# Layer rounds of a graph network on one core: the one-hot compares in another shape, and three loads at other units of a lap

## The chip, the cores and the metric

One core of one Trainium2 chip runs the whole kernel. The metric is the device time of one execution in microseconds. Before the change it is 7810.91 us, the median of 3 runs (7801.71 to 7812.89).

## What is computed

A graph of N = 6250 nodes with 64 features and E = 200000 edges sorted by destination, with 16 attributes per edge. Three message layers, then one softmax aggregation, with a layer norm and a residual around each:

```python
h = jnp.maximum(_layernorm(x, axis=-1), 0.0)
for l in range(3):
    m = relu(concat([h[dst], h[src], edge_attr]) @ msg_w[l] + msg_b[l])
    agg = segment_sum(m, dst)
    h = relu(concat([h, agg]) @ upd_w[l] + upd_b[l])
x = x + h
h = jnp.maximum(_layernorm(x, axis=-1), 0.0)
msg = relu(h[src]) + 1e-7
w = softmax of msg * t over the edges of one dst
x = x + relu((segment_sum(msg * w, dst) + h) @ W1 + b1) @ W2 + b2
```

## The kernel before

**Rounds, turns, laps, units.** The edges are gone through four times: three layer rounds (`round_edges` on each engine) and one closing round (the softmax). A round has 14 turns of 14 units; a turn is two laps of 7 units. A unit is 512 edges of the first half of the edge list and 512 of the second, 1024 edges side by side. So a round is 28 laps or 196 units, and the three layer rounds are 84 laps.

**Two ways to the source rows.** Of the 7 units of a lap, units 0 to 5 get the rows `table[src]` by indirect DMA from GpSimd: `fetch` issues 8 gathers of 128 rows each (L531, tile `G`), 48 per lap, 1344 per round. The indices lie in `idx` (one buffer for each lap of a turn), loaded by SP (`load_idx`, L396). A ring of 12 slots `G` lets GpSimd run ahead of the readers. The seventh unit, `dense(j)`, has no gathers: TensorE picks its rows out of the node table with one-hot matmuls. For that, VectorE compares the unit's 1024 source numbers with the 49 columns of the table. `spread` (L1062) makes `away`, the source number less the partition's first node, as int16, from the int32 rows `near` that SP loads to all partitions (L404); `hot` (L1070) compares `away` with a column number a and writes 1024 bf16 to one of 14 slots `oh`; `pick` (L803) multiplies the slot with three bf16 pieces of the table, 6 matmuls. The 49 compares and picks of a lap are spread out, 7 to each unit, and `spread` for the next lap stands at unit 4.

**Order of work in a layer round.** Each engine runs its own list in order; they meet at semaphores only.

- SP, for each unit j: the attributes `At` (L433), then `V`, the rows of the destination side (L437, two DMAs of 128 KB), both into two buffers, after the unit two before has left them. Ahead of these, at unit 1 of a lap, it loads for the next lap the segment flags `keep` (two DMAs of 224 KB to 64 partitions each), `idx` (24 KB) and `near` (512 KB):

```python
if j % LAP == 1:
    sp.wait_ge(s_ready, freed(w, 2))
    load_keep(i * LAPS + (q + 1), 1 - q)
    sp.wait_ge(b_ready, freed(w, 2))
    load_idx(i * LAPS + (q + 1), 1 - q)
    sp.wait_ge(away_ready, (l * TURNS + i) * LAPS + (q + 1))
    load_near(i * LAPS + (q + 1))
```

- TensorE: transposes of `V` into psV (L829), attributes and gathered rows into psB (L835, L838), the transposes of the unit before's sums into psS (`turn_sums`, L812), 7 picks into psD (42 matmuls). In the dense unit the attributes close psD (L848).
- VectorE: the scan that fills the destination rows (`afill`, L1106), the sum with psB or psD (`pre`, L1110), three compares of the next unit, the segment-sum scan (`sT`, L1117), four more compares.
- ScalarE: relu of `pre`, the copy of the sums to `So` and its store.

**The closing round** has the same laps, with its own lists; there the number of compares per unit follows LATE, and SP loads only `keep`, `idx` and `near` (`turn` in the sync block).

The change touches the constants, the tiles `near`, `away`, `oh`, `round_edges` and `turn` of SP, `pick`, `spread`, `hot`, and the host's padding of `src_rows`.

## Time and profile before

| what | value |
|---|---|
| runs | 7810.91 us median of 3, 7801.71 to 7812.89 |
| the profiled execution | 7810.76 us, its span 7808.9 us |
| granted TensorE clock, mean | 0.895 |
| busy: PE, DVE, POOL, ACT | 83%, 67%, 73%, 21% of the span |
| gathers L531 | 5376, mean 986 ns |
| compares L1070 | 5488, mean 439 ns |
| picks L803 | 32928 matmuls, 3796.6 us busy |

A row names an engine (PE is TensorE, DVE VectorE, POOL GpSimd, ACT ScalarE, SPq SP's queue), a line, and out<-in; times are us from the span's start unless marked ns. The clock is the share of the full 2.4 GHz that was granted; it has two levels, 1.2 and 2.4 GHz, so a mean between 0.5 and 1 is a mix of both.

### The profile page before, as it was taken

To read this page: it belongs to the slowest core of one execution; us is meant where nothing else is said; L and a number is where in the kernel's file an instruction comes from. 1 tells how busy PE (TensorE), PEld (TensorE's weight loads), DVE (VectorE), ACT (ScalarE), POOL (GpSimd) and SP (SyncE) were. 2 spreads that over 40 slices of the span, in tenths; PEclk is the share of its full clock that TensorE was granted. 3 is DMA by queue.
4 is the path that set the end of the run, shared out by engine and by line. 5 is a ranking of instruction groups with operands and counts; after the bars stand their busy time and mean duration, and the time that the engine had idled before them with its cause. 6 is when DMAs were issued, how large, how long until landed. Compare 5 with 4: busy or idle time off the path is not lost. (4 is left out here: it accounts for less than half of the span.)

```text
span 7808.9 us, 146215 instructions
## 1 busy us (share of the span) xinstructions
PE 6464.4 (83%) x45931; PEld 3676.4 (47%) x45931; DVE 5269.1 (67%) x9173; ACT 1671.9 (21%) x2928; POOL 5721.9 (73%) x5779
## 2 busy tenths in 40 slices
PE   2599999999589999999949999999986777777777
PEld 1355555555245555555525555555543444444444
DVE  6366666666356666666626666666667888888886
ACT  0011111111111111111111111111113454544453
POOL 3777777777677777777777777777766777777774
PEclk9999999999789999999969999999987888888886
DMA  8344444444244444444424444444432444444442
GB/s 340 79 106 115 108 108 109 109 109 109 55 101 110 106 115 107 109 110 109 105 50 107 109 110 107 115 109 109 108 86 85 128 131 127 130 126 131 126 133 86
DMA packets 1180192, 884.88 MB, mean 113 GB/s; under 512 B 802627, under 2 KB 954886, under 8 KB 1179462
## 3 DMA queue, kind: packets, MB, share of 16 engines
q1 hardware_dynamic: 731414, 318.56, 16.4%
q10 hardware_dynamic: 262720, 361.38, 12.8%
q0 software_dynamic: 185456, 195.90, 11.9%
q8 instruction: 502, 8.22, 0.4%
q14 instruction: 100, 0.82, 0.0%
HBM read 500.86 MB, written 374.35 MB: 112 GB/s over the span
## 5 line engine op out<-in xcount | busy, mean ns | idle before, releaser
L531 POOL DMA_INDIRECT G<-table,idx x5376 | 5302.3, 986 | 1700.5 <-issue 1646.9
L803 PE MATMUL psN<-oh,pieces 128*64 128x512 bf16 x32928 | 3796.6, 387 | 21.8 <-issue 21.8
L803 PEld LDWEIGHTS psN<-oh,pieces 128*64 128x64 bf16 x32928 | 1839.7, 112 | 1748.3 <-issue 167.8
L1070 DVE TENSOR_SCALAR oh<-away 128x1024 bf16<-128x1024 int16 x5488 | 2093.3, 439 | 178.2 <-PE psN L803 100.5
L1117 DVE TENSOR_TENSOR_SCAN sT<-keep,sT,psN 128x512 f32<-128x512 uint8 x588 | 750.2, 1276 | 559.3 <-ACT psN L626 552.8
L630 ACT ACTIVATE So<-psS 128x512 f32<-128x512 f32 x588 | 352.2, 599 | 3334.4 <-PE psS L812 3334.4
L1106 DVE TENSOR_TENSOR_SCAN afill<-keep,afill,psV 128x512 f32<-128x512 uint8 x588 | 746.8, 1270 | 470.3 <-PE psV L829 469.8
L829 PE MATMUL psV<-ident,V 128*128 128x128 f32 x2352 | 416.8, 303 | 579.8 <-DMA V<-start_rows 556.7
L838 PEld LDWEIGHTS psB<-ident,G 128*128 128x128 f32 x4032 | 569.8, 218 | 478.5 <-issue 407.9
L838 PE MATMUL psB<-ident,G 128*128 128x128 f32 x4032 | 676.9, 319 | 32.8 <-DMA G<-table,idx 32.4
L1110 DVE TENSOR_TENSOR pre<-afill,psB 128x512 f32<-128x512 f32 x504 | 346.4, 687 | 492.9 <-PE psB L838 487.9
L829 PEld LDWEIGHTS psV<-ident,V 128*128 128x128 f32 x2352 | 266.1, 149 | 858.1 <-issue 509.7
L626 ACT ACTIVATE psN<-pre 128x512 f32<-128x512 f32 x588 | 353.7, 602 | 1463.7 <-DVE pre L1110 935.8
L835 PE MATMUL psB<-At,wc 32*128 32x512 f32 x1008 | 641.0, 719 | 0.0
L903 PE MATMUL psS<-ident,sT 128*128 128x128 f32 x784 | 167.6, 345 | 395.0 <-DVE sT L1219 395.0
L812 PE MATMUL psS<-ident,sT 128*128 128x128 f32 x2364 | 429.6, 310 | 25.9 <-DVE sT L1117 25.6
L812 PEld LDWEIGHTS psS<-ident,sT 128*128 128x128 f32 x2364 | 362.5, 210 | 38.1 <-DVE sT L1117 27.9
L903 PEld LDWEIGHTS psS<-ident,sT 128*128 128x128 f32 x784 | 118.6, 211 | 478.0 <-DVE sT L1219 447.5
L1110 DVE TENSOR_TENSOR pre<-afill,psN 128x512 f32<-128x512 f32 x84 | 57.8, 688 | 397.9 <-PE psN L848 397.9
L1202 DVE TENSOR_TENSOR_SCAN big<-psV,big,pre 128x512 f32<-128x512 f32 x196 | 251.7, 1284 | 93.5 <-ACT pre L689 83.1
L1216 DVE TENSOR_TENSOR_SCAN afill<-psS,afill,big 128x512 f32<-128x512 f32 x196 | 249.9, 1275 | 0.0
L1219 DVE TENSOR_TENSOR_SCAN sT<-psS,sT,big 128x512 f32<-128x512 f32 x196 | 246.1, 1256 | 0.0
(144 smaller groups left out, 3432.7 us busy)
## 6 DMA issues: line engine op xcount, KB each, us to landing
V<-start_rows SPq DMA_DIRECT2D x1176, 128.0 KB
sums<-So ACTq DMA_DIRECT2D x1176, 128.0 KB
numden<-So ACTq DMA_DIRECT2D x392, 256.0 KB
G<-table,idx POOLq DMA_INDIRECT x5376
near<-src_rows SPq DMA_DIRECT2D x112, 512.0 KB
start_rows<-So ACTq DMA_DIRECT2D x32, 1617.0 KB, 12.2
keep<-keep_d SPq DMA_DIRECT2D x226, 224.0 KB
maxima<-big ACTq DMA_DIRECT2D x196, 256.0 KB
```

Source lines behind the costliest of these rows:

```text
L531: pool.indirect_dma_start(out=G[:, g, k, h, :], out_offset=None, in_=table, in_offset=bass.IndirectOffsetOnAxis(ap=idx[:, q, c + 2 * k + h ...
L626: nc.scalar.activation(psK[:, :], pre[:, r, :], ACT.Relu).then_inc(m_ready, 1)
L630: nc.scalar.activation(rows, psS[r][:, :].rearrange("p (k h f) -> p k h f", k=K, h=2), ACT.Copy).then_inc(so_ready, 1)
L803: ins = pe.matmul(psD[D * h:D * h + D, :], pieces[:, a, s, :], oh[:, n, h * UE:(h + 1) * UE], start=(a == 0 and s == 0), stop=False, skip_ ...
L812: ins = pe.transpose(psS[r][:, k * P:(k + 1) * P], by_k(sT[:, r, :], k), ident[:, :])
L829: ins = pe.transpose(by_k(psV[r][:, :], k), V[:, r, k].rearrange("p h f -> p (h f)"), ident[:, :])
L835: pe.matmul(psB[r][:, :], wc[:, :], At[:, r, :], start=True, stop=False)
L838: ins = pe.matmul(by_k(psB[r][:, :], k), G[:, slot(j), k].rearrange("p h f -> p (h f)"), ident[:, :], start=False, stop=(k == K - 1))
L1070: ts(oh[:, oh_at(q, a), :], away[:, q, :], float(a), None, ALU.is_equal).then_inc(oh_ready, 1)
L1106: nc.vector.tensor_tensor_scan(afill[:, r, :], kept, psV[r][:, :], afill[:, 1 - r, UE - 1:UE], ALU.mult, ALU.add).then_inc(filled, 1)
L1110: nc.vector.tensor_tensor(pre[:, r, :], afill[:, r, :], (psD if dense(j) else psB[r])[:, :], ALU.add)\
L1117: nc.vector.tensor_tensor_scan(sT[:, r, :], kept, psK[:, :], sT[:, 1 - r, UE - 1:UE], ALU.mult, ALU.add).then_inc(s_ready, 1)
```

## The change

Two things in the layer rounds, and what follows from them elsewhere.

1. **The shape of the compares.** `away` is now read as 3 rows of 342 (at a pitch of 344) and `oh` written as 2 rows of 513 (at a pitch of 514), 1026 elements in place of one run of 1024. `near` has 1026 numbers, two of them padding. In the closing round (`late=True`) the compares are 2 rows of 512 on both sides; one more `spread` before that round writes `away` in that layout.
2. **The places of SP's loads.** `near` is loaded at unit 2, `keep` at unit 3, and `idx` at the dense unit 6. Since `idx` then holds the lap after the next, lap 1's indices are loaded ahead of the rounds, and the load waits until the sixth unit's gathers of the lap have landed. In the closing round `idx` follows the same rule.

```diff
@@ -58,6 +58,9 @@
 ...
 PIECES = 3
+NEAR = 2 * (UE + 1)
+AWAY = NEAR // 3 + 2
+assert NEAR % 3 == 0 and NEAR // 2 % 2 == 1
 LATE = (10, 10, 10, 10, 9, 0, 0)
@@ -145,9 +148,9 @@
 ...
         idx = sb("idx", [P, LAPS, FETCHED * 2 * K], I32)
-        near = sb("near", [P, 2 * UE], I32)
-        away = sb("away", [P, LAPS, 2 * UE], I16)
-        oh = sb("oh", [P, OH_SLOTS, 2 * UE], BF16)
+        near = sb("near", [P, NEAR], I32)
+        away = sb("away", [P, LAPS, 3 * AWAY], I16)
+        oh = sb("oh", [P, OH_SLOTS, 2, NEAR // 2 + 1], BF16)
         pieces = sb("pieces", [P, NT, PIECES, D], BF16)
@@ -205,6 +208,19 @@
 ...
         psF, psL = psS[1], psV[1]
+
+        def near_rows(late):
+            if late:
+                return near[:, :].rearrange("p (h e) -> p h e", h=2)[:, :, 0:UE]
+            return near[:, :].rearrange("p (r e) -> p r e", r=3)
+
+        def away_rows(q, late):
+            if late:
+                return away[:, q, 0:2 * UE].rearrange("p (h e) -> p h e", h=2)
+            return away[:, q, :].rearrange("p (r e) -> p r e", r=3)[:, :, 0:NEAR // 3]
+
+        def hot_rows(n, late):
+            return oh[:, n, :, 0:UE if late else NEAR // 2]

@@ -333,7 +350,7 @@
 ...
         keep_next = keep_d[:, 1:1 + HALF].rearrange("h (l e) -> h l e", e=PAD)
-        rows_l = src_rows.rearrange("(l e) -> l e", e=2 * UE)
+        rows_l = src_rows.rearrange("(l e) -> l e", e=NEAR)
         attr_u = attr.rearrange("c (u e) -> u c e", e=UE)
@@ -422,13 +439,18 @@
 ...
                         w, q = (l * TURNS + i) * TURN + j, j // LAP
-                        if j % LAP == 1:
-                            sp.wait_ge(s_ready, freed(w, 2))
+                        if j % LAP == 2:
+                            sp.wait_ge(away_ready, (l * TURNS + i) * LAPS + (q + 1))
+                            sp.sem_inc(sp_turn, 1)
+                            load_near(i * LAPS + (q + 1))
+                        if j % LAP == 3:
+                            sp.wait_ge(s_ready, freed(w, 4))
+                            sp.sem_inc(sp_turn, 1)
                             load_keep(i * LAPS + (q + 1), 1 - q)
-                            sp.wait_ge(b_ready, freed(w, 2))
-                            load_idx(i * LAPS + (q + 1), 1 - q)
-                            sp.wait_ge(away_ready, (l * TURNS + i) * LAPS + (q + 1))
-                            load_near(i * LAPS + (q + 1))
+                        if j % LAP == LAP - 1:
+                            sp.wait_ge(gathered[slot(j - 1)], (l * TURNS + i) * 128 + 128)
+                            sp.sem_inc(sp_turn, 1)
+                            load_idx(i * LAPS + (q + 2), q)
                         sp.wait_ge(b_ready, freed(w, 2))
@@ -441,6 +463,7 @@
 ...
             load_idx(0, 0)
+            load_idx(1, 1)
             load_near(0)
@@ -469,10 +492,13 @@
 ...
                     load_keep(i * LAPS + (q + 1), 1 - q, keep_next)
-                    sp.wait_ge(b_ready, done(v + LAYERS * UNITS))
-                    load_idx(i * LAPS + (q + 1), 1 - q)
-                    sp.wait_ge(away_ready, (i + LAYERS * TURNS) * LAPS + (q + 1))
+                    sp.wait_ge(away_ready, (i + LAYERS * TURNS) * LAPS + (q + 2))
+                    sp.sem_inc(sp_turn, 1)
                     load_near(i * LAPS + (q + 1))
+                    if not last:
+                        sp.wait_ge(gathered[slot(q * LAP + FETCHED - 1)], i * 128 + (LAYERS * TURNS * 128 + 128))
+                        sp.sem_inc(sp_turn, 1)
+                        load_idx(i * LAPS + (q + 2), q)

@@ -800,7 +826,7 @@
 ...
                     for h in range(2):
-                        ins = pe.matmul(psD[D * h:D * h + D, :], pieces[:, a, s, :], oh[:, n, h * UE:(h + 1) * UE],
+                        ins = pe.matmul(psD[D * h:D * h + D, :], pieces[:, a, s, :], oh[:, n, h, 0:UE],
                                         start=(a == 0 and s == 0), stop=False, skip_group_check=True)
@@ -1056,18 +1082,18 @@
 ...

-            def spread(n, q):
+            def spread(n, q, late=False):

                 dve.wait_ge(near_loaded, n * 16 + 16)
-                ts(away[:, q, :], near[:, :], node_f[:, 0:1], None, ALU.subtract).then_inc(away_ready, 1)
-
-            def hot(t, q, a):
+                ts(away_rows(q, late), near_rows(late), node_f[:, 0:1], None, ALU.subtract).then_inc(away_ready, 1)
+
+            def hot(t, q, a, late=False):

 ...
                 if a == 0:
-                    dve.wait_ge(away_ready, t * LAPS + q + 1)
+                    dve.wait_ge(away_ready, t * LAPS + q + (2 if late else 1))
                 dve.wait_ge(oh_used, freed(n, OH_SLOTS))
-                ts(oh[:, oh_at(q, a), :], away[:, q, :], float(a), None, ALU.is_equal).then_inc(oh_ready, 1)
+                ts(hot_rows(oh_at(q, a), late), away_rows(q, late), float(a), None, ALU.is_equal).then_inc(oh_ready, 1)

@@ -1225,7 +1251,7 @@
 ...
                 for a in late_steps(x):
-                    hot(i + LAYERS * TURNS, q, a)
+                    hot(i + LAYERS * TURNS, q, a, late=True)

@@ -1234,10 +1260,12 @@
 ...
                     if j % LAP == 4 and not (last and j // LAP == LAPS - 1):
-                        spread((i + LAYERS * TURNS) * LAPS + (j // LAP + 1), 1 - j // LAP)
-
+                        spread((i + LAYERS * TURNS) * LAPS + (j // LAP + 1), 1 - j // LAP, late=True)
+
+            spread(LAYERS * ALL_LAPS, 0, late=True)
+            dve.wait_ge(away_ready, LAYERS * ALL_LAPS + 2)
             for a in range(LAP, LATE[0]):
-                hot(LAYERS * TURNS, 0, a)
+                hot(LAYERS * TURNS, 0, a, late=True)
             front(0, 0)
@@ -1289,9 +1317,11 @@
 ...
     laps = src.reshape(2, ALL_LAPS, LAP, P, K)[:, :, :FETCHED].transpose(1, 3, 2, 4, 0).reshape(ALL_LAPS, -1)
-    rows = src.reshape(2, ALL_LAPS, LAP, UE)[:, :, FETCHED].transpose(1, 0, 2).reshape(ALL_LAPS, -1)
+    rows = np.zeros((ALL_LAPS, 2, NEAR // 2), np.int32)
+    rows[:, :, :UE] = src.reshape(2, ALL_LAPS, LAP, UE)[:, :, FETCHED].transpose(1, 0, 2)
+    rows = rows.reshape(ALL_LAPS, -1)
     src_seam = src[HALF - 1:]
-    src, src_rows = (np.concatenate([a, a[:1]]).reshape(-1) for a in (laps, rows))
+    src, src_rows = (np.concatenate([a, a[:2]]).reshape(-1) for a in (laps, rows))
     dst = np.full((EP,), N, np.int32)
```

The order of SP's list shows the second part. Before, a layer round's units 0 (its end) and 1; `At` and `V` are the loads of a unit, ISA and REGISTER_ALU rows are the queue's waits and address steps:

```order
L437 DMA V<-start_rows 128x4x64
L426 REGISTER_ALU
L400 ISA [waits s_ready]
L400 DMA keep<-keep_d 64x3584
L400 REGISTER_ALU
L400 DMA keep<-keep_d 64x3584
L396 ISA [waits b_ready]
L396 DMA idx<-src 128x48
L430 ISA
L404 ISA [waits away_ready]
L404 DMA near<-src_rows 128x1024
L433 ISA [waits b_ready]
```

All four loads stand ahead of unit 1's `At` and `V`, behind a wait for the dense unit's sum (s_ready). Now, the same place, from the end of unit 1's loads to unit 3's first:

```order
L459 DMA V<-start_rows 128x4x64
L443 ISA
L421 ISA [waits away_ready]
L421 DMA near<-src_rows 128x1026
L454 REGISTER_ALU
L455 ISA [waits b_ready]
...
L417 REGISTER_ALU [waits s_ready]
L417 DMA keep<-keep_d 64x3584
L417 REGISTER_ALU
L417 DMA keep<-keep_d 64x3584
L454 REGISTER_ALU
L455 ISA [waits b_ready]
```

Nothing stands ahead of unit 1's loads any more; `near` follows them, and `keep` follows unit 2's. And now, at the dense unit, which had no load of its own kind before:

```order
L459 DMA V<-start_rows 128x4x64
L451 ISA
L413 ISA [waits gathered5]
L413 DMA idx<-src 128x48
L454 REGISTER_ALU
L455 ISA [waits b_ready]
L455 DMA At<-attr 32x512
```

The dense unit's `At` and `V` now stand behind a wait for the gathers of unit 5. On VectorE the order stays; the shapes change. Before, at the first lap's compares ahead of the rounds:

```order
L1053 TENSOR_SCALAR seam_all<-seam_all 128x1
L1054 CAST seam_i<-seam_all 128x3
L1062 TENSOR_SCALAR away<-near,node_f 128x1024
L1070 TENSOR_SCALAR oh<-away 128x1024 x7
L1078 CAST pieces<-big 128x49x64
```

Now:

```order
L1079 TENSOR_SCALAR seam_all<-seam_all 128x1
L1080 CAST seam_i<-seam_all 128x3
L1088 TENSOR_SCALAR away<-near,node_f 128x3x342
L1096 TENSOR_SCALAR oh<-away 128x2x513 x7
L1104 CAST pieces<-big 128x49x64
```

The count of compares is the same; what each writes is 2 rows of 513.

## Rows read from the trace of the kernel before

**Rows 1.** Windows: first layer round, closing round; us, busy per engine, PEclk, DMA share, GB/s.
```profile
255.00:1990.00 1735.00, 1603.43 (x11396) 893.02 (x11398) 1132.08 (x1962) 231.73 (x386) 1325.49 (x1344) 0.93 0.43 109
...
5905.00:7674.00 1769.00, 1299.64 (x10222) 781.27 (x10224) 1497.88 (x2525) 864.88 (x1534) 1322.23 (x1343) 0.86 0.41 126
```

**Rows 2.** Groups by line, first layer round: busy us, mean ns, idle before.
```profile
L531 POOL DMA_INDIRECT G<-table,idx x1344 | 1326.4, 987 | 409.8 <-issue 407.3 <-PE psN L848 1.5 <-PE psB L838 0.9
```

**Rows 3.** Timeline of one lap's turn, gathers and VectorE: start us, us, engine, line, operation.
```profile
1007.17 1.45 DVE L1070 TENSOR_SCALAR oh<-away 128x1024 bf16<-128x1024 int16 x4
...
1008.35 1.08 POOL L531 DMA_INDIRECT G<-table,idx  x1 [0.30 <-issue]
...
1009.74 0.94 POOL L531 DMA_INDIRECT G<-table,idx  x1 [0.30 <-issue]
...
1010.99 0.94 POOL L531 DMA_INDIRECT G<-table,idx  x1 [0.30 <-issue]
...
1014.74 0.69 DVE L1110 TENSOR_TENSOR pre<-afill,psN 128x512 f32<-128x512 f32 x1 [4.94 <-PE psN L848]
...
1016.52 1.27 DVE L1117 TENSOR_TENSOR_SCAN sT<-keep,sT,psN 128x512 f32<-128x512 uint8 x1
...
1017.91 1.67 DVE L1070 TENSOR_SCALAR oh<-away 128x1024 bf16<-128x1024 int16 x4
...
1019.50 1.27 DVE L1106 TENSOR_TENSOR_SCAN afill<-keep,afill,psV 128x512 f32<-128x512 uint8 x1
1020.03 0.94 POOL L531 DMA_INDIRECT G<-table,idx  x1 [0.30 <-issue]
...
1020.80 0.69 DVE L1110 TENSOR_TENSOR pre<-afill,psB 128x512 f32<-128x512 f32 x1
...
1021.41 1.10 DVE L1070 TENSOR_SCALAR oh<-away 128x1024 bf16<-128x1024 int16 x3
```

**Rows 4.** The same timeline, TensorE and SP's queue.
```profile
1013.51 1.12 PE L848 MATMUL psN<-At,wc 32*128 32x512 f32 x2
...
1017.96 1.20 SPq L400 DMA_DIRECT2D keep<-keep_d  x2
...
1020.06 0.35 SPq L404 DMA_DIRECT2D near<-src_rows  x1
...
1020.39 6.08 PE L803 MATMUL psN<-oh,pieces 128*64 128x512 bf16 x42
...
1021.17 1.34 SPq L437 DMA_DIRECT2D V<-start_rows  x2
...
1028.08 0.66 PE L829 MATMUL psV<-ident,V 128*128 128x128 f32 x4 [1.61 <-DMA V<-start_rows]
```

**Rows 5.** Waits of TensorE, first round behind its start: us in total, times, longest.
```profile
PE psV L829 <- DMA V<-start_rows: 97.8, 26, 4.7
...
PE psB L838 <- DMA G<-table,idx: 5.8, 6, 2.1
```

**Rows 6.** Windows of units 0, 1 and 2 of that lap (columns as rows 1).
```profile
1015.34:1028.08 12.74, 11.13 (x60) 5.92 (x61) 9.78 (x19) 1.80 (x3) 9.69 (x11) 0.73 0.68 174
1028.08:1037.51 9.43, 9.43 (x60) 5.42 (x61) 5.03 (x9) 1.20 (x2) 7.29 (x8) 0.82 0.39 94
1037.51:1045.37 7.86, 7.86 (x63) 4.45 (x61) 5.55 (x10) 1.20 (x2) 6.03 (x7) 1.00 0.39 102
```

**Rows 7.** Groups by line and shape, whole span: xcount, busy us, mean ns, idle before.
```profile
L1062 DVE TENSOR_SCALAR away<-near,node_f 128x1024 int16<-128x1024 int32 x112 | 85.1, 760 | 5.8 <-DVE sT L1219 5.6
...
L975 DVE SCALAR_TENSOR_TENSOR m<-pre,node_f,sT 128x784 f32<-128x784 int32 x49 | 50.7, 1035 | 1.8
...
L1020 DVE SCALAR_TENSOR_TENSOR m<-G,node_f,sT 128x256 f32<-128x256 int32 x49 | 23.4, 483 | 52.4 <-DMA G<-dst,row_i 52.3
```

**Rows 8.** Waits of GpSimd in the closing round.
```profile
POOL G L531 <- DMA idx<-src: 41.2, 15, 6.7
```

**Rows 9.** DMA issues of the whole span: xcount, KB each, median us to landing.
```profile
out<-res SPq DMA_DIRECT2D x12, 128.0 KB, 1.7
```

More of the change, by code:

```diff
@@ L270, in build @@
         pool_turn = sem("pool_turn")
+        sp_turn = sem("sp_turn")
         pe_turn = sem("pe_turn")
```

## The prediction, made before the changed kernel ran

> **What bounds the kernel now.** I read the page first, and the row of the whole span says little: TensorE is busy for 83% and GpSimd for 73%. So I went stage by stage with the windows. The three layer rounds take 1735 us each, the closing round 1769 us [rows 1], and VectorE is busy for 1132 us of the one and 1498 us of the other. What is bound differs between them.
>
> In a layer round the groups by line settle it: 1344 gathers were busy for 1326.4 us and idle in between for 409.8 us, together 1736 us, the whole round [rows 2]. The idle time is 0.305 us per gather and stands under "issue": it is the gap of one instruction to the next, not a wait. GpSimd thus issues gathers from the first to the last without a stop, one in 1736.2 / 1344 = 1.292 us, and 48 of them make a lap of 62.0 us.
>
> The timeline of one lap shows what a gather costs when nothing disturbs it, and when something does [rows 3]. While VectorE waits 4.94 us for the dense unit's picks, gathers follow each other in 1.25 us (0.94 busy, 0.30 between). The gather at 1008.35, beside four compares, took 1.08, and the next came 1.39 us later. 48 quiet gathers would be 60.0 us, so the disturbance is worth 2.0 us of a lap.
>
> TensorE is close behind. It hardly waits for gathers, 5.8 us in 27 laps, but 26 times, about once a lap, for `V`, 97.8 us in all [rows 5]. The same lap shows why [rows 4]: SP issues `keep` only at 1017.96, when the dense unit's sum has ended (1016.52 and 1.27 [rows 3]), then `idx` and `near`, and `V` of unit 1 at 1021.17; it lands 6.9 us later, behind 1 MB of flags and source rows. Unit 0 took 12.74 us at a granted clock of 0.73, a mix of 1.2 and 2.4 GHz, of which 1.61 us were that wait; unit 2 took 7.86 us at full clock [rows 6].
>
> **The change, part by part: the compares.** Each now covers 1026 elements as 3 rows read and 2 rows written. No row of the trace has that shape, so its length is bounded from both sides. Below: as now, four in 1.45 us or three in 1.10 us, 0.36 us from one to the next [rows 3]. Above: one element in a step, for which the rows of 784 and 256 elements give (1035 - 483) / 528 = 1.045 ns per element and so 1035 + 242 x 1.045 = 1288 ns [rows 7]. Between them lies two elements in a step, 513 steps: `pre`, 512 steps, holds VectorE for 0.61 us from its start to the next compare (1020.80 to 1021.41 [rows 3]); and `spread`, 1024 elements of another type, takes 0.76 us [rows 7]. I take 0.61, the row with the same number of steps and nothing converted.
>
> The Trainium skill, Vector Engine (DVE) Microarchitecture Reference, 5.1 Performance modes, lets a one-source operation use both ports only if the outermost counts of source and destination are both even or equal; 3 and 2 are neither, and 16-bit rows with unit step then run two elements per step through one port. No run here shows it yet; by it the compare is the 513 steps chosen above.
>
> What it costs VectorE per lap: 49 x 0.61 = 29.9 us in place of 49 x 0.36 = 17.6. The rest of its list, start to start, is `afill` 1.30, `pre` 0.61 and `sT` 1.39 [rows 3], 7 x 3.30 = 23.1, and `spread` 0.8. It also stands still for the dense unit's picks: 4.94 us now [rows 3], about 3.9 when its last four compares end 4 x 0.25 = 1.0 us later. Sum 57.7 us: under the 60.0 of GpSimd, so the 12.3 us more are hidden, by gathers that would otherwise be waited for. The margin is 2.3 us a lap, 0.05 us per compare.
>
> What it gives GpSimd: if a one-port compare leaves the gathers alone, 2.0 us per lap. `spread` has 3 rows on both sides and may still disturb; it meets one or two gathers of a lap at 0.14 us each, so 0.2 us stay. Net 1.8 us.
>
> Here the trace and a page differ on the size. The gather at 1020.03 (0.94 long), inside the scan at 1019.50 [rows 3], shows an operation with one SBUF input leaving a gather alone; compares cost it 0.14 us. The Trainium skill, SBUF — State Buffer, Who interferes with whom, agrees on the first and says for the second that a two-port operation blocks GpSimd for its whole length. By that today's lap could be 60.0 + 17.6 = 77.6 us; the row has 62.0, and the quiet gather is the floor by either.
>
> **The loads of SP.** Nothing stands ahead of unit 1's `V` now. Its attributes need the dense unit's bank, ready at 1013.51 + 1.12 = 1014.63 [rows 4]; issued then, even a landing of 6.9 us ends at 1022, and the picks of unit 0 end at 1026.47 (20.39 + 6.08). The wait goes: up to 97.8 us per round on TensorE. `near` comes behind that `V` and ahead of unit 2's, which is needed a unit later; `keep` likewise. Each has a unit of 7.86 us to land, and I cost both at nothing. `idx` is the risky one: it waits for unit 5's gathers, and the dense unit's `At` and `V` are queued behind it. From that landing TensorE has the unit less its psV and At, 7.86 - 0.66 - 1.12 = 6.1 us of work [rows 4, 6]. SP needs about 1.1 us before `V`'s issue (two issues like `near`'s 0.35 and the steps between) and 1.34 for the pair; landing takes between 1.7 us (128 KB of another tensor, [rows 9]) and 6.9. So it lands 4.1 to 8.0 us after the gathers: no wait, or 1.9 us per lap. I take none, nearer to the row with no queue ahead.
>
> TensorE's lap without the wait is at most 11.13 (unit 0 at that lower clock) + 6 x 7.86 = 58.3, and 0.75 more since `sT` of the dense unit now follows three compares of 0.61 in place of 0.36: 59.0. So GpSimd stays the last to finish, at 60.2.
>
> **The closing round** keeps its compares. GpSimd waits 41.2 us for `idx` there [rows 8], and the new rule removes that; but VectorE, busy for 1498 of 1769 us, sets the pace, so I cost it at 0 (bounds 0 and -41). The added `spread` is 0.8 us.
>
> **Sum**, against the profiled execution (7810.8 us, 1.9 more than its span, and equal to the median of the runs): 84 laps x -1.8 = -151; each of three rounds ends behind one dense `sT` that is 0.75 us later, +2; `spread` +1. In all -148: **7663 us**.
>
> **The rivals.**
> - *VectorE becomes the path (ends slower).* Place: the compares of the layer rounds. A lap needs 23.1 + 0.8 + 3.9 of stillness + 49 compares; it passes GpSimd's 60.0 from 0.66 us per compare and today's 62.0 from 0.70. At `spread`'s 0.76 the lap is 65.0: 84 x 3.0 = +252, 8063. At one element per step, 1.29, it is 91 us, +2436, 10250. For it: the thin margin. Against: `pre`'s 0.61. 9%. The Trainium skill, VectorE: DVE Perf Modes, Rules for kernel authors, asks for dense 16-bit operands to get four elements per step and so speaks against this change. By that page's table (58 cycles and one per step at 0.96 GHz) a compare grows from 328 to 595 ns, an estimate of 13 us per lap and +1100 us, 8911, if VectorE were the path; the trace has its idle time to take them.
> - *TensorE ends above GpSimd.* If the lower clock stays in units 0 and 1 as in that lap [rows 6], it is 11.13 + 9.43 + 5 x 7.86 + 0.75 = 60.6: 84 x -1.4 = -118, 7696 with the 3 of the ends; with part of the dense unit's wait, up to 62. 20%.
> - *The change does not do what it says:* the compares still disturb, or the gathers are slow for another reason. The lap stays at 62.0: 7814. 5%.
> - *More is won:* the closing round does wait for `idx`, another -41: 7622. 4%.
>
> **How the numbers follow.** The forecast has 62%. The range reaches from a lap with no disturbance left (-168, less the spread of the runs) to a lap of 61.3: 7640 to 7750. It leaves out the first rival, the third, the fourth and a little of the second, 20%. A difference under 0.2% (16 us) can't be told from none. Faster: 62 + 19 + 4 = 85%; same 5%; slower 9 + 1 = 10%.
>
> **What would show it.** Right: compares near 690 ns (as `pre`, 0.69 [rows 3]) in the groups by line, gathers at 945 to 950 ns mean, laps of 60.2 us, no waits for `V`, and waits for gathers (5.8 us now) of several us per lap at units 4 and 5. Wrong: gathers with long gaps (GpSimd waiting for a slot: another engine is the bound), compares over 0.7 us, `sT` as what TensorE waits for, or waits for `V` in the dense unit.

## The result, and the profile after

The changed kernel takes **7641.05 us** (median of 4 runs, 7638.12 to 7644.73) against 7811.9 us for the kernel before (median of 4): a ratio of 0.9782 with a 95% interval of 0.9767 to 0.9796, or 171 us less. The forecast was 7663, the range 7640 to 7750. The profiled execution has a span of 7636.3 us where the one before had 7808.9, and a mean granted clock of 0.917 where it was 0.895.

First the windows, as in [rows 1]: the first layer round and the closing round of the changed kernel (us; busy time of PE, PEld, DVE, ACT, POOL; PEclk; DMA share; GB/s).

```profile
255.00:1940.00 1685.00, 1563.18 (x11466) 871.60 (x11468) 1461.62 (x1973) 233.17 (x389) 1269.72 (x1343) 0.97 0.44 112
5735.00:7500.00 1765.00, 1298.20 (x10214) 784.59 (x10216) 1496.29 (x2524) 864.02 (x1533) 1319.99 (x1344) 0.86 0.41 127
```

The window that holds the first layer round is 50 us shorter, VectorE's busy time in it grew from 1132 to 1462 us, and the closing round is the same. By the gathers' own times in the timeline: from the first to the last gather a layer round took 1734.8, 1735.4 and 1733.7 us before, and 1679.2, 1679.2 and 1679.3 now, together 166.3 us less; the three stretches from a round's last gather to the next round's first gather lost 1.5 to 1.7 us each, 4.8 together; the start lost 1.1; from the first gather of the closing round to the end it was 1904.2 and is 1903.8. The sum, 172.6, is the difference of the spans.

The groups by line and shape over the whole span (xcount, busy us, mean ns, idle before):

```profile
L557 POOL DMA_INDIRECT G<-table,idx x5376 | 5134.5, 955 | 1663.5 <-issue 1656.2 <-PE psB L864 3.4 <-PE psB L912 2.1
...
L1096 DVE TENSOR_SCALAR oh<-away 128x1026 bf16<-128x1026 int16 x4123 | 2558.0, 682 | 73.5
...
L1096 DVE TENSOR_SCALAR oh<-away 128x1024 bf16<-128x1024 int16 x1365 | 516.7, 435 | 102.6 <-PE psN L829 98.9 <-issue 0.2
...
L1088 DVE TENSOR_SCALAR away<-near,node_f 128x1026 int16<-128x1026 int32 x85 | 108.1, 1272 | 0.3 <-DMA near<-src_rows 0.3
```

The compares of the layer rounds now take 682 ns; those of the closing round are the old 435. The gathers' mean of 955 ns mixes the layer rounds with the closing round, where 1344 of them were busy for 1319.99 us (982 ns, the second window). `spread` went from 760 ns [rows 7] to 1272.

The timeline of the same place in a lap as [rows 3], VectorE and GpSimd (start us, us, engine, line, operation), now reads:

```profile
988.60 0.69 DVE L1136 TENSOR_TENSOR pre<-afill,psN 128x512 f32<-128x512 f32 x1 [3.04 <-PE psN L874]
...
989.10 0.95 POOL L557 DMA_INDIRECT G<-table,idx  x1 [0.30 <-issue]
989.20 1.87 DVE L1096 TENSOR_SCALAR oh<-away 128x1026 bf16<-128x1026 int16 x3
...
990.35 0.94 POOL L557 DMA_INDIRECT G<-table,idx  x1 [0.30 <-issue]
...
991.60 0.95 POOL L557 DMA_INDIRECT G<-table,idx  x1 [0.30 <-issue]
992.38 2.47 DVE L1096 TENSOR_SCALAR oh<-away 128x1026 bf16<-128x1026 int16 x4
...
992.85 0.95 POOL L557 DMA_INDIRECT G<-table,idx  x1 [0.30 <-issue]
...
994.10 0.95 POOL L557 DMA_INDIRECT G<-table,idx  x1 [0.30 <-issue]
```

The gathers beside the compares follow each other in 1.25 us, as those beside nothing. In [rows 3] the gather beside the compares put the next one off to 1.39. Over a round it is 1679.2 / 1343 = 1.250 us, so a lap of 48 is 60.0 us, and GpSimd never stands still.

SP and TensorE around unit 1 of the same lap, as in [rows 4]:

```profile
975.46 0.36 SPq L413 DMA_DIRECT2D idx<-src  x1
...
989.22 0.65 PE L855 MATMUL psV<-ident,V 128*128 128x128 f32 x4 [0.73 <-issue]
989.23 1.74 SPq L459 DMA_DIRECT2D V<-start_rows  x2
...
991.34 0.36 SPq L421 DMA_DIRECT2D near<-src_rows  x1
...
994.30 1.20 SPq L417 DMA_DIRECT2D keep<-keep_d  x2
...
997.72 0.66 PE L855 MATMUL psV<-ident,V 128*128 128x128 f32 x4
```

The `V` that unit 1 reads at 997.72 was issued at 989.23, 8.5 us earlier, with only that unit's attributes just ahead of it; before, it was issued at 1021.17 and asked for at 1026.47. The windows of units 0, 1 and 2 of that lap, against [rows 6]:

```profile
989.22:997.72 8.50, 8.12 (x61) 4.54 (x61) 8.34 (x13) 1.80 (x3) 6.50 (x7) 1.00 0.84 209
997.72:1005.57 7.85, 7.85 (x62) 4.45 (x60) 7.69 (x12) 1.20 (x2) 5.88 (x7) 1.00 0.55 149
1005.57:1013.43 7.86, 7.86 (x62) 4.45 (x61) 7.70 (x12) 1.20 (x2) 6.03 (x7) 1.00 0.40 106
```

Units 0 and 1 took 12.74 + 9.43 = 22.17 us before and take 16.35 now. Of the 5.8 us of this lap only 1.61 were the wait for `V`; the rest goes with the granted clock, 0.73 and 0.82 then and 1.00 now.

That lap is not the average one. Over 25 laps of each round, the first two and the last left out, units 0 and 1 took 12.56 + 10.87 = 23.43 us in the trace of the kernel before, and 9.29 + 7.86 = 17.15 in that of the changed one. The 6.3 us between them are 3.8 of the wait and 3.0 of unit 1, behind the wait, less 0.5 that unit 0 now takes longer otherwise. Unit 1 ran for more than 0.5 us at the lower clock in 73 of the 75 laps, and does in none now. In unit 0, ahead of the wait, such a stretch was there in 19 of the 75 laps and is there in 23 now, so the lower clock of unit 0 in [rows 6] has not gone.

The waits of TensorE from 300 to 1930 us, as in [rows 5] (us in total, times, longest):

```profile
PE psB L864 <- DMA G<-table,idx: 79.9, 68, 2.2
PE psS L838 <- DVE sT L1143: 19.8, 24, 1.1
```

No wait for `V` is left. TensorE waits for gathers instead, 3 us a lap. That is what an engine behind the bound looks like.

### The profile page after: what moved, and what is told of

Same layout as the page of the kernel before. It is cut to its first block and busy times, and to the rows that moved or that the text cites. A ratio compares the mean times of both kernels' runs of the same rounds, so it can differ in the third digit from the quotient of the medians.

```text
span 7636.3 us, 146577 instructions
## 1 busy us (share of the span) xinstructions
PE 6332.1 (83%) x45931; PEld 3607.6 (47%) x45931; DVE 6256.4 (82%) x9174; ACT 1670.5 (22%) x2928; POOL 5552.2 (73%) x5779
## 5 line engine op out<-in xcount | busy, mean ns | idle before, releaser
L557 POOL DMA_INDIRECT G<-table,idx x5376 | 5134.5, 955 | 1663.5 <-issue 1656.2
L1096 DVE TENSOR_SCALAR oh<-away 128x1026 bf16<-128x1026 int16 (+1 forms) x5488 | 3074.7, 621 | 176.1 <-PE psN L829 98.9
L864 PEld LDWEIGHTS psB<-ident,G 128*128 128x128 f32 x4032 | 533.2, 206 | 644.9 <-DMA G<-table,idx 443.8
L864 PE MATMUL psB<-ident,G 128*128 128x128 f32 x4032 | 636.2, 305 | 243.0 <-DMA G<-table,idx 242.0
L1143 DVE TENSOR_TENSOR_SCAN sT<-keep,sT,psN 128x512 f32<-128x512 uint8 x588 | 748.2, 1272 | 92.9 <-ACT psN L652 91.3
L855 PE MATMUL psV<-ident,V 128*128 128x128 f32 x2352 | 386.9, 287 | 282.2 <-DMA V<-start_rows 255.1
L861 PE MATMUL psB<-At,wc 32*128 32x512 f32 x1008 | 570.0, 645 | 0.0
L855 PEld LDWEIGHTS psV<-ident,V 128*128 128x128 f32 x2352 | 246.9, 141 | 554.7 <-issue 551.3
```

Source lines behind the costliest of these rows:

```text
L557: pool.indirect_dma_start(out=G[:, g, k, h, :], out_offset=None, in_=table, in_offset=bass.IndirectOffsetOnAxis(ap=idx[:, q, c + 2 * k + h ...
L855: ins = pe.transpose(by_k(psV[r][:, :], k), V[:, r, k].rearrange("p h f -> p (h f)"), ident[:, :])
L861: pe.matmul(psB[r][:, :], wc[:, :], At[:, r, :], start=True, stop=False)
L864: ins = pe.matmul(by_k(psB[r][:, :], k), G[:, slot(j), k].rearrange("p h f -> p (h f)"), ident[:, :], start=False, stop=(k == K - 1))
L1096: ts(hot_rows(oh_at(q, a), late), away_rows(q, late), float(a), None, ALU.is_equal).then_inc(oh_ready, 1)
L1143: nc.vector.tensor_tensor_scan(sT[:, r, :], kept, psK[:, :], sT[:, 1 - r, UE - 1:UE], ALU.mult, ALU.add).then_inc(s_ready, 1)
```

## The experiments

The lengths of laps below are the mean distance of the dense unit's `sT` from lap to lap in the timeline, 27 distances in a round. Times of several runs of the kernel before, beside these, had medians of 7815 to 7819 us.

**Compares alone.** SP's loads go back to their old places, `idx` in the closing round too.

```diff
-                        if j % LAP == 2:
+                        if j % LAP == 1:
+                            sp.wait_ge(s_ready, freed(w, 2))
+                            load_keep(i * LAPS + (q + 1), 1 - q)
+                            sp.wait_ge(b_ready, freed(w, 2))
+                            load_idx(i * LAPS + (q + 1), 1 - q)
                             sp.wait_ge(away_ready, (l * TURNS + i) * LAPS + (q + 1))
...
                             load_near(i * LAPS + (q + 1))
-                        if j % LAP == 3:
...
-                        if j % LAP == LAP - 1:
...
```

> One-port compares as in the change, SP's loads at their old places (in the layer rounds keep, idx and near ahead of unit 1's attributes and V; in the closing round idx behind the dense unit's sum). Theory (both parts are needed): compares stay at 682 ns and quiet gathers at 945 ns, but V of unit 1 is again issued only behind the dense unit's sT, which now ends 0.75 us later, so TensorE waits for V some 25 times a round, 98 us or more, its lap is 62 to 64 us, and GpSimd has idle time that ends on TensorE. Time 7810 to 7980, no gain over the kernel before. Rival (the compares alone give the gain, the moved loads nothing): lap stays at 60.0 to 60.4 and the time is 7640 to 7680.

Measured: 7899.91 us (7890.84 to 7904.22), a ratio of 1.0101 (1.0084 to 1.0118) to the kernel before: 1% slower. Gathers take 944 ns in the layer rounds, but a lap is 63.2 us. The waits of TensorE (first row) and GpSimd (second) from 300 to 1930 us:

```profile
PE psV L846 <- DMA V<-start_rows: 102.5, 26, 5.1
POOL G L548 <- DMA idx<-src: 52.4, 16, 5.6
```

The windows of units 0, 1 and 2 of a lap (columns as above):

```profile
1406.93:1420.06 13.13, 11.13 (x60) 5.93 (x61) 12.85 (x19) 1.80 (x3) 7.41 (x8) 0.74 0.67 166
1420.06:1429.44 9.38, 9.38 (x60) 5.55 (x61) 5.61 (x8) 1.20 (x2) 6.94 (x9) 0.82 0.42 92
1429.44:1437.30 7.86, 7.86 (x63) 4.45 (x61) 7.52 (x12) 1.20 (x2) 6.03 (x7) 1.00 0.42 105
```

And stretches of 2 us around the wait for `V` in it (us, PE busy, PEclk, DMA share, GB/s):

```profile
1416.00:1418.00 2.00, 2.00 (x20) 1.00 1.06 322
1418.00:1420.00 2.00, 0.06 (x2) 1.00 0.97 220
1420.00:1422.00 2.00, 1.94 (x7) 0.91 0.20 40
1422.00:1424.00 2.00, 2.00 (x10) 0.50 0.21 33
1424.00:1426.00 2.00, 2.00 (x15) 0.74 0.29 56
1426.00:1428.00 2.00, 2.00 (x22) 1.00 1.03 251
```

`V` is 2.00 us late here, and 102.5 / 26 = 3.9 us on average. Behind the wait, with TensorE busy again, the granted clock falls to its lower level (0.50, 1.2 GHz): by the means of 0.91, 0.50 and 0.74 for 0.36 + 2 + 1.04 = 3.4 us. Units 0 and 1 take 13.13 + 9.38 = 22.5 us, nearly as in [rows 6], where the change's take 16.35. On the average of the 75 laps they take 24.6 us, 1.1 more than the 23.4 of the kernel before, and the other five units 38.6 in both: the longer lap lies in these two. GpSimd, no longer disturbed, runs ahead, until it too waits (for `idx`). The one-port compares alone thus hand the lap to TensorE, and it ends above the old 62.0.

**Loads alone.** The compares and `spread` in the form of the closing round, two-port, everywhere.

```diff
-            def spread(n, q, late=False):
+            def spread(n, q, late=True):
...
-            def hot(t, q, a, late=False):
+            def hot(t, q, a, late=True):
...
```

> The moved loads alone: every compare is the two-port 128x1024 one again. Theory (GpSimd bounds the layer rounds, and its gathers are lengthened by two-port compares): compares back at 435 ns or less, gathers at 986 ns and 1.292 us from one to the next, lap 62.0; the waits for V are gone but TensorE waits as long for gathers instead. Time 7812 within 15 us, no gain. Rival (the wait for V was what bound a lap): up to 97.8 us a round come back, 7520 to 7640.

Measured: 7811.29 us, a ratio of 0.9992 (0.9983 to 1.0002): no change. The groups by line and shape, and behind them TensorE's wait for gathers from 300 to 1930 us:

```profile
L557 POOL DMA_INDIRECT G<-table,idx x5376 | 5305.8, 987 | 1661.9 <-issue 1651.5 <-PE psB L864 7.9 <-PE psB L912 1.5
...
L1096 DVE TENSOR_SCALAR oh<-away 128x1024 bf16<-128x1024 int16 x5488 | 2088.8, 439 | 176.0 <-PE psN L829 99.3
```

The wait:

```profile
PE psB L864 <- DMA G<-table,idx: 119.6, 81, 2.8
```

The waits for `V` are gone, and TensorE waits longer for gathers, 119.6 us, in their place. The lap is 62.0 us: GpSimd's, with two-port compares beside it. So each half of the change alone is worth nothing or less, and both together 171 us.

**What bounds next.** Seven gathers in a unit in place of eight (the counts that the others wait for follow). The kernel leaves out the eighth's 128 rows.

```diff
...
-                    for h in range(2):
+                    for h in range(1 if k == K - 1 else 2):
...
```

> The changed kernel with 7 gathers in a unit in place of 8, in all rounds (it leaves out the rows of the last k of the second half; zeros stand there). It shows what bounds a layer lap next, once GpSimd needs only 42 x 1.25 = 52.5 us. Theory (the prediction's sums): TensorE at most 59.0 or VectorE 57.7 us: the layer laps fall from 60.0 to 57.7 to 59.0, 84 x 1.0 to 2.3 = 84 to 190 us less than the changed kernel in the layer rounds, and the closing round, where VectorE sets the pace, stays within 20 us. Rival (VectorE or TensorE is already level with GpSimd): laps stay at 59.5 to 60.0. Rival (both are far below): laps fall to 55 or less, over 400 us.

Measured: 7328.68 us. The first gather of the closing round starts 5169.1 us after the first of all, where it was 5478.6; so the layer rounds lost 309.5 us, and the closing round took 1904.4 in place of 1903.8. The lap is 56.5 us. It was expected between 57.7 and 59.0, and the gain was under-estimated. VectorE's rows in a lap:

```profile
1501.89 2.48 DVE L1097 TENSOR_SCALAR oh<-away 128x1026 bf16<-128x1026 int16 x4
1504.28 1.27 DVE L1133 TENSOR_TENSOR_SCAN afill<-keep,afill,psV 128x512 f32<-128x512 uint8 x1
1508.39 0.69 DVE L1137 TENSOR_TENSOR pre<-afill,psN 128x512 f32<-128x512 f32 x1 [2.83 <-PE psN L874]
...
1514.56 1.27 DVE L1133 TENSOR_TENSOR_SCAN afill<-keep,afill,psV 128x512 f32<-128x512 uint8 x1
...
1522.03 1.27 DVE L1133 TENSOR_TENSOR_SCAN afill<-keep,afill,psV 128x512 f32<-128x512 uint8 x1
```

Its wait for TensorE, from 330 to 1730 us:

```profile
DVE pre L1137 <- PE psN L874: 69.4, 24, 3.1
```

From one `afill` to the next is 7.47 us with no gap, so VectorE paces this kernel: 7 x 7.47 + 1.19 (`spread`, start to start) + 2.83 = 56.3. The four compares take 1504.28 - 1501.89 = 2.39 us, 0.597 each, where 0.61 was taken; the stillness for the dense unit is 2.8 to 2.9 us, where 3.9 was. VectorE has 3.7 us a lap to spare under GpSimd, not 2.3, and TensorE, which kept this pace, has at least as much.

**Seven, and three, compares more on VectorE**, whose results nobody uses. Below the edit for seven; for three, `x < 3`.

```diff
+        spare = sb("spare", [P, 2, NEAR // 2 + 1], BF16)
...
+                        if x < 7:
+                            ts(spare[:, :, 0:NEAR // 2], away_rows(q, False), -1.0, None, ALU.is_equal)
```

> The changed kernel with seven spare one-port compares more in each layer lap on VectorE, one per unit, whose results nobody uses. Each takes 0.61 us from start to start, 4.3 us a lap. Theory (VectorE's lap is 57.7 under GpSimd's 60.0): lap 62.0, 84 x 2.0 = +168, 7809. If VectorE has more idle time than the sum says (under 55.7): no change, 7641. If it is already the path: +4.3 x 84 = +361, 8002.

Measured: 7729.78 us (7708.54 to 7756.28), 89 us more than the changed kernel where 168 were expected. VectorE's rows of a late lap:

```profile
1515.93 1.27 DVE L1133 TENSOR_TENSOR_SCAN afill<-keep,afill,psV 128x512 f32<-128x512 uint8 x1
...
1524.00 1.27 DVE L1089 TENSOR_SCALAR away<-near,node_f 128x1026 int16<-128x1026 int32 x1
1525.19 1.27 DVE L1133 TENSOR_TENSOR_SCAN afill<-keep,afill,psV 128x512 f32<-128x512 uint8 x1
...
1538.32 0.69 DVE L1137 TENSOR_TENSOR pre<-afill,psN 128x512 f32<-128x512 f32 x1 [3.80 <-PE psN L875]
```

TensorE's, of the same lap:

```profile
1530.20 1.13 PE L839 MATMUL psS<-ident,sT 128*128 128x128 f32 x4 [3.26 <-DVE sT L1144]
1531.26 5.90 PE L830 MATMUL psN<-oh,pieces 128*64 128x512 bf16 x42
```

A unit is 8.07 us without a gap, and the lap 7 x 8.07 + 1.19 + 3.80 = 61.5: VectorE's. With the stillness of the run with seven gathers, 2.83, it would be 60.5. But the first dozen laps of two of the rounds still ran at 59.9 to 61.2, with 2.5 us of stillness (25.2 us in 10 waits, from 330 to 930 us). GpSimd went on at 59.9 throughout; the distance from a round's last gather to its last `sT` grew to 40.0, 43.1 and 58.2 us, from 19.6. So the mechanism is the first rival's of the prediction, and its price begins later than the sum had it.

The rows of TensorE show what makes the stillness jump from 2.5 to 3.8 us in the middle of a round. In a late lap TensorE itself waits 3.26 us for VectorE's sum just ahead of the dense unit's 42 picks; the granted clock over these picks is 0.79, and they take 5.90 us. In an earlier lap of the same round, from 804.82 us on, they take 4.73 at 1.00. In all three rounds the picks take 5.8 us or more in the laps in which the stillness is 3.7 to 3.9, each behind a wait of 2.5 to 3.3 us, and 4.73 in all others. So VectorE, once late, makes TensorE wait; TensorE's clock falls behind that wait, and VectorE waits the longer for the picks.

> The changed kernel once more, on the chip of the next two, so that these are set against it directly: 7641 within 10 us, layer laps of 60.0.

> The changed kernel with three spare one-port compares more in each layer lap on VectorE, whose results nobody uses; start to start one takes 0.595 us in the run with seven, so 1.8 us a lap. With 42 gathers in place of 48 VectorE's lap was 56.3. Theory (VectorE has 3.7 us a lap to spare under GpSimd's 60.0): lap 60.0 throughout and the time of the unchanged copy beside it within 12 us. Rival (the margin is nearer to the 2.3 us of the prediction's sum, or less, and the laps stretch as they did with seven): the last sT of a round falls behind the last gather by more than the 19.6 us of the changed kernel, and the time grows by 20 us or more.

Measured: the copy 7635.79 us (7630.50 to 7644.88), three compares more 7631.25 us (7630.50 to 7634.73): no change, with laps of 59.9 in both. Their last `sT` comes 19.5 to 20.1 us after the last gather, as in the changed kernel. 1.8 us a lap of VectorE's work are hidden.

**Each load back at unit 1 alone.** `near`, then `keep`, then `idx`.

```diff
-                        if j % LAP == 2:
+                        if j % LAP == 1:
                             sp.wait_ge(away_ready, (l * TURNS + i) * LAPS + (q + 1))
...
```

> The changed kernel with near (the 512 KB of source rows) loaded at unit 1 again, ahead of that unit's attributes and V; keep stays at unit 3, idx at unit 6. It waits for nothing there, since the spread that frees its place ran in the lap before, so it is issued right away and V lands some us later. Theory (V was late because it was issued late, behind keep's wait for the dense sum, not because of the bytes ahead of it): no waits for V, lap 60.0, 7641 within 15 us. Rival (the bytes ahead of V are the cost): TensorE waits 1 to 4 us a lap for V as in the kernel with all loads at unit 1 (3.8 us there), lap up to 63.2, 7650 to 7900.

Measured: 7633.73 us (7632.44 to 7636.41), a ratio of 0.9764 (0.9749 to 0.9779), no waits for `V`: the changed kernel's time. It is no test of bytes right ahead of `V`: `near`, which waits for nothing, is issued 7.6 us or more ahead of unit 1's `V` and has landed 1.5 to 6.2 us before that is issued.

```diff
+                        if j % LAP == 1:
+                            sp.wait_ge(s_ready, freed(w, 2))
...
+                            load_keep(i * LAPS + (q + 1), 1 - q)
...
-                        if j % LAP == 3:
-                            sp.wait_ge(s_ready, freed(w, 4))
...
-                            load_keep(i * LAPS + (q + 1), 1 - q)
```

> The changed kernel with keep loaded at unit 1 again, where it waits for the dense unit's sT; near stays at unit 2, idx at unit 6. V of unit 1 is issued behind that wait, some 1.8 us earlier than with idx and near between, and lands with 512 KB less ahead. With all three at unit 1 TensorE waited 3.8 us a lap for V and the lap was 63.2. Theory (the wait for the sum is most of the cost): V still arrives after TensorE asks for it, 0.5 to 2 us a lap, and the lap is 60.3 to 62: 7665 to 7810. Rival (keep is harmless alone): no waits for V, 7641 within 15 us.

Measured: 7670.54 us (7662.94 to 7672.96), 37 more than with `near` there, with laps of 60.3 to 60.6. TensorE's wait from 300 to 1930 us:

```profile
PE psV L855 <- DMA V<-start_rows: 61.4, 26, 4.1
```

So `keep` alone, which waits for the dense unit's sum, brings back 61.4 of the 102.5 us of waits, a lap above GpSimd's, and the slow end of a round (29 to 37 us behind the last gather). `near` ahead of the same `V` brings back nothing. In the kernel with all three the wait of `keep` also holds up `idx`, `near` and `V` behind it.

Both the wait and the bytes of `keep` have a part in this. By the issues and landings of unit 1's `V` in the traces (medians of 75 laps), it is issued 3.2 us before TensorE asks for it here, and 8.5 in the changed kernel; and it lands 5.7 us after its issue here, behind `keep`'s 448 KB, and 3.8 in the changed kernel. By these numbers, landing in 3.8 it would be 0.6 us late, a quarter of the wait; landing in 5.7 after an issue as early as the changed kernel's, not at all. No run has the wait without the bytes.

```diff
+                        if j % LAP == 1:
+                            sp.wait_ge(b_ready, freed(w, 2))
...
+                            load_idx(i * LAPS + (q + 1), 1 - q)
...
-                        if j % LAP == LAP - 1:
-                            sp.wait_ge(gathered[slot(j - 1)], (l * TURNS + i) * 128 + 128)
...
-                            load_idx(i * LAPS + (q + 2), q)
...
```

> The changed kernel with idx loaded at unit 1 again (behind the dense unit's picks), and in the closing round behind the dense unit's sum; keep stays at unit 3, near at unit 2. Theory (idx at unit 1 costs nothing as long as GpSimd bounds the lap, for then it is under one unit ahead of TensorE and needs the indices late): no idle time of GpSimd for idx in the layer rounds, laps of 60.0, 7641 within 15 us; in the closing round GpSimd waits for idx again and the end does not move. Rival (its place at unit 6 is needed): GpSimd idles 1 to 5 us a lap for idx, 7720 to 8000.

Measured: 7638.49 us (7635.63 to 7640.47), laps of 59.9. GpSimd waits for `idx` again in the closing round, 52.3 us in 16 waits from 5735 to 7500 us, and the time is the changed kernel's. The move of `idx` to unit 6 gains nothing in either round.

**`spread` in the two-port form.** The source rows are laid out as 3 pitched rows, so that read and write both have 3 in the layer rounds; four small operations lay them out once for the closing round.

```diff
...
-            return near[:, :].rearrange("p (r e) -> p r e", r=3)
+            return near3[:, :, 0:NEAR // 3]
...
```

> The changed kernel with the source rows laid out as 3 pitched rows of 342, so that spread reads 3 rows and writes 3 rows in the layer rounds (in the changed kernel its read is one run of 1026 and its write 3 rows, and it takes 1272 ns). Theory (an operation with equal counts on both sides goes two-port and slows gathers; the prediction's 0.2 us a lap was right for such a spread, but the change's spread is no such operation): spread takes 0.76 to 0.85 us, the gathers beside it follow each other in 1.39 us in place of 1.25, lap 60.1 to 60.3, 7650 to 7665. Rival (spread does not matter): gathers stay at 1.25 throughout and the time is 7641 within 6 us.

Measured: 7640.09 us (7638.77 to 7646.12). `spread` falls from 1272 to 955 ns on average, and some gathers are slow again. The gathers of a round span 1679.6, 1678.4 and 1678.5 us; in the three runs before it, on the same chip, they span 1676.7 on the average (the changed kernel's 1679.2 above were taken apart from these, with 1.250 us from gather to gather where these have 1.248). That is 2.1 us in 28 laps, 0.08 a lap, some 6 us of the whole, less than the runs can tell, and less than the 0.1 to 0.3 of the theory. Three meetings of `spread` with gathers in the timeline:

```profile
975.77 0.92 DVE L1092 TENSOR_SCALAR away<-near,node_f 128x1026 int16<-128x1026 int32 x1
...
975.86 1.30 POOL L561 DMA_INDIRECT G<-table,idx  x1 [0.30 <-issue]
...
1034.90 0.94 POOL L561 DMA_INDIRECT G<-table,idx  x1 [0.30 <-issue]
...
1035.39 1.14 DVE L1092 TENSOR_SCALAR away<-near,node_f 128x1026 int16<-128x1026 int32 x1
...
1816.87 0.92 DVE L1092 TENSOR_SCALAR away<-near,node_f 128x1026 int16<-128x1026 int32 x1
...
1817.31 0.94 POOL L561 DMA_INDIRECT G<-table,idx  x1 [0.30 <-issue]
```

A gather that starts 0.09 us after `spread` takes 1.30; one that starts 0.44 after it takes its usual 0.94; and where `spread` starts 0.49 us into a gather it is `spread` that takes longer, 1.14 for 0.92.

**Seven two-port compares more in a lap of the closing round**, results unused.

```diff
...
                     hot(i + LAYERS * TURNS, q, a, late=True)
+                ts(spare[:, :, 0:UE], away_rows(q, True), -1.0, None, ALU.is_equal)
```

> The changed kernel with seven spare two-port compares more in each lap of the closing round, one per unit, whose results nobody uses; each takes 0.36 us from start to start, 2.5 us a lap, 70 us over 28 laps. The layer rounds are as they were. Theory (VectorE sets the pace of the closing round): +35 to +70 us, some of it taken by VectorE's waits for used one-hot slots. Rival (another engine does, or VectorE's waits take it all): under +12 us.

Measured: 7695.41 us (7686.63 to 7698.03), 59.6 more than the copy beside it, for 196 compares of 0.36 us or 70 us. From the first gather of the closing round to the end it is 1966.5 us, where the copy has 1911.6. VectorE sets the closing round's pace.

## Why the prediction was right

**GpSimd bounds the layer rounds: right.** The loads alone left the lap at 62.0; fewer gathers brought it to 56.5.

**A one-port compare leaves gathers alone: right, and to the full.** The 2.0 us of a lap that the disturbance cost came back whole, and the compare's price, 0.61 from start to start and near 690 ns, measured 0.60 and 682. The Trainium skill, Vector Engine (DVE) Microarchitecture Reference, 5.1 Performance modes, had it on two elements per step through one port for counts of 3 and 2; 682 ns for 513 steps beside the 688 of `pre` with 512 agrees.

**The residue of 0.2 us a lap for `spread`: wrong**, and with it 17 us of the miss. The prediction took 3 rows on both sides to disturb. In the change the 3 rows of the read touch, and those of the write don't; 1272 ns is near the 1288 that stood as the upper bound, one element per step. With pitched rows on both sides it is 955, so it is the touching rows that make the difference; that the read then counts as one run of 1026 is the likely reason, not a measured one. No gather of the layer rounds is slowed beside it. The run with equal counts shows the residue that was meant, at 0.08.

**The ends of rounds, costed at +3, came out at -5:** the last `sT` follows the last gather by 19.6 us, 21.0 before. The step of 0.75 us behind it was counted; what the moved loads save ahead of it was not. The run with the loads alone shows that: there the last `sT` follows by 18.8 to 19.2, so the loads take off some 2 us and the longer compares put back 0.3 to 0.9. These two terms, 17 + 8, make up the miss, which is 24.6 us against the profiled execution (148 forecast, 172.6 measured) and 22 against the median. What is left of the sum, -168, stands against -166.3.

**The loads: right that the wait goes and that it is hidden, silent on what that hides.** The sum counted the gain once, at the gathers, and the loads at nothing. The runs show that the loads are the condition: with `keep` at unit 1 TensorE's lap is 60.3 to 60.6 and with all three 63.2. TensorE's lap without the wait was put at up to 59.0, with unit 0 at a clock of 0.73 in every lap, and the rival that TensorE ends above GpSimd, at 20%, added unit 1 at 0.82. Both readings rest on the one lap of [rows 6]. Over 75 laps unit 0 had such a stretch in 19, and has it in 23 now, while that of unit 1, in 73, went with the waits. So the bound of 59.0 took one lap's clock for every lap's, and the rival did not come; it needed unit 1's lower clock to stay without the wait.

**VectorE becomes the path: did not come**, by a margin that was 3.7 and not 2.3 us a lap; seven compares more, 4.2 us, bring it, three do not. The rule of the Trainium skill, VectorE: DVE Perf Modes, Rules for kernel authors, that spoke against the change, is true of the compare (439 ns before, 682 now) and of no weight here, since VectorE had that time.

**The closing round: right at 0.** The waits of [rows 8] vanished and gained nothing, as `idx` put back shows from the other side; VectorE's spare compares show who sets the pace.

**Signs.** Laps of 60.0 (60.2 forecast), gathers of 945 ns in the layer rounds, compares of 682 ns, no waits for `V`, and waits for gathers, most of them at units 4 and 5, came as written.

## What to carry to other kernels

An engine that stands idle a third of a stage can pay for one that never is: look for what its instructions do to the neighbour, not for how long they take, and price the slower form against its idle time. Before such a trade look at who is second: TensorE hardly waited for gathers, held by a load that queued behind a waiting one, and without moving that the trade lost 1%. In a list that is issued in order, look at what each load waits for: here 512 KB that waited for nothing had landed before the needed load was issued, and were free; 448 KB behind a wait cost 30 to 37 us, for the wait took the needed load's lead, and the bytes then made it land later.

## What was not expected of the hardware

The port that VectorE and GpSimd share. In [rows 3] four compares put the next gather off by 0.14 us. In the run with equal counts the cost of a meeting of `spread` (0.92 us alone) with a gather (0.94 alone) depends on which part of the one meets which part of the other. Over all meetings of its layer rounds: a gather that begins 0.08 to 0.44 us behind `spread` takes longer by 0.36 falling to nothing; one that begins 0.28 to 0.50 ahead, by 0.02 rising to 0.24; one that begins 0.50 to 0.70 ahead takes its usual time, and `spread` up to 0.22 longer. The Trainium skill, SBUF — State Buffer, Who interferes with whom, says that whichever of the two comes first holds the pair for its whole instruction and the other waits. The trace does not agree as to the whole instruction: a gather that began 0.15 us ahead of `spread` lay beside it for 0.8 us, and neither took longer. Which parts of each hold the port was not measured by itself.

A wait of TensorE costs more than its length. After 2.00 us without work the granted clock was at 0.50 for 3.4 us of busy time, and the two units around the wait took 22.5 us where they take 16.35 at 1.00. The drop behind the wait, in unit 1, comes and goes with the late `V`: in 73 of 75 laps before, in 75 with the compares alone, in 57 with `keep` alone at unit 1, in none of the changed kernel's. Unit 0's own drop, ahead of that wait, is another: in that lap it begins about 1 us behind a gap of 0.65 us, at 1408, and it is there in some laps of every one of these kernels (19, 33, 30 and 23 of 75). Why in these is open. The changed kernel's waits for gathers are as long (2.2 us at most), and its clock from 255 to 1940 us is 0.97: here some of them lower it too, but the time is GpSimd's.

A late bound shows late. GpSimd can run far ahead of TensorE: with the compares alone a unit's last gather ended 44 us, in the middle, and at most 52 us before TensorE read its rows, and in the changed kernel 3 us and at most 10. So an engine that is 1 us a lap too slow shows first at the end of a round, as a longer tail behind the last gather, while the gathers' own pace stays at 59.9 (seven compares more, and `keep` at unit 1).
